# Transposing quantized activations with the DMA instead of TensorE in a two-layer feed-forward block

**Profile.** How to read it: one execution, slowest core, us unless ns; L and a number is a source line. 1 busy time by engine, 2 the same in 40 slices (tenths; PEclk the granted TensorE clock), 3 DMA queues, 4 the chain that set the end, 5 groups by cost and what they waited for, 6 DMA issues and landing times.

```text
span 5126.4 us, 78192 instructions; the slowest of 8 cores (5109.4 to 5126.4 us)
## 1 busy us (share of the span) xinstructions
PE 4613.8 (90%) x27783; PEld 2518.4 (49%) x27783; DVE 3042.5 (59%) x4014; ACT 2474.4 (48%) x2854; POOL 697.9 (14%) x1414
## 2 busy tenths in 40 slices
PE   3489999999999999988888886999999999999999
PEld 3434444444444444446666663444444444444444
DVE  5655555555555555537777775555555555555554
ACT  3444444444444444437777773444444444444443
POOL 0021111111111111100000001111111111111111
PEclk8789999999999999989999997999999999999999
DMA  7511111011111111111222211001100000011000
GB/s 242 161 46 34 35 40 34 34 34 34 34 34 37 39 34 34 34 50 67 87 90 88 83 67 62 34 34 37 39 34 34 34 34 34 34 39 36 34 34 25
DMA packets 69531, 262.07 MB, mean 51 GB/s; under 512 B 7048, under 2 KB 7200, under 8 KB 68896
## 3 DMA queue, kind: packets, MB, share of 16 engines
q1 hardware_dynamic: 69152, 257.07, 14.6%
HBM read 156.38 MB, written 100.66 MB: 50 GB/s over the span
## 4 chain that ended last, share of the span: by engine, by line
PE 58%; issue 14%; DVE 11%; ACT 10%; DVEq 1%; DMA 1%; ACTq 0%; SPq 0%; POOL 0%; POOLq 0%
PE f_po L720 35%; PE f_pm L707 9%; PE g_pg L982 9%; ACT f_sqj L571 3%; DVE f_col L468 3%; ACT f_h L563 2%; PE f_pt L693 2%; ACT f_q2T L587 2%; DVE f_bnb L451 2%; DVE f_bnb L452 1%; DVE g_xnT L853 1%; PE f_pt L681 1%; DVE g_xg L885 1%; ACT g_xnB L908 1%; PE g_to L997 1%
## 5 line engine op out<-in xcount | busy, mean ns | idle before, releaser
L720 PE MATMUL f_po<-w2T,f_q2T 128*128 128x512 fp8e4 x8192 | 1850.6, 379 | 130.6 <-ACT f_q2T L587 130.6
L707 PE MATMUL f_pm<-w1T,f_q1T 128*128 128x512 fp8e4 x8192 | 1818.8, 380 | 9.2 <-ACT f_q1T L579 9.2
L720 PEld LDWEIGHTS f_po<-w2T,f_q2T 128*128 128x128 f16 x8192 | 776.6, 98 | 1036.1 <-issue 188.5
L707 PEld LDWEIGHTS f_pm<-w1T,f_q1T 128*128 128x128 f16 x8192 | 798.4, 98 | 952.7 <-issue 22.4
L563 ACT ACTIVATE f_h<-f_h 128x1024 f32<-128x1024 f32 x512 | 538.2, 1051 | 1058.9 <-DVE f_h L486 1058.9
L486 DVE SCALAR_TENSOR_TENSOR f_h<-f_pm,f_col,f_b1c 128x1024 f32<-128x1024 f32 x512 | 655.5, 1280 | 436.7 <-PE f_pm L707 436.7
L587 ACT ACTIVATE f_q2T<-f_pt 128x1024 f16<-128x1024 f16 x512 | 506.9, 1014 | 711.5 <-PE f_pt L693 711.5
L522 DVE SCALAR_TENSOR_TENSOR f_xb<-f_po,f_col,f_xb 128x1024 f32<-128x1024 f32 x128 | 164.3, 1284 | 1150.5 <-PE f_po L720 1086.6
L493 DVE TENSOR_REDUCE f_col<-f_h 128x1 f32<-128x1024 f32 x512 | 621.8, 1214 | 28.7 <-ACT f_h L563 27.3
L571 ACT ACTIVATE f_sqj<-f_h 128x2048 bf16<-128x2048 f32 x256 | 485.8, 1898 | 0.3
L627 POOL TENSOR_TENSOR f_xb<-f_xb,f_b2c 128x1024 f32<-128x1024 f32 x128 | 301.8, 2358 | 750.3 <-DVE f_xc L462 750.3
(11 more groups left out here) (89 smaller groups left out, 3142.1 us busy)
## 6 DMA issues: line engine op xcount, KB each, us to landing
p_ring<-L_ffn_w SPq DMA_DIRECT2D x80, 512.0 KB, 6.6
f_xb<-L_attn_x SPq DMA_DIRECT2D x64, 512.0 KB, 4.2
xs<-f_xb SPq DMA_DIRECT2D x64, 512.0 KB, 2.8
g_xg<-xs SPq DMA_DIRECT2D x32, 1024.0 KB, 4.9
xs<-g_xg SPq DMA_DIRECT2D x32, 1024.0 KB, 4.0
f_xb<-xs SPq DMA_DIRECT2D x64, 512.0 KB, 3.9
y<-f_xb SPq DMA_DIRECT2D x64, 512.0 KB, 2.9
p_ring<-L_attn_Wa SPq DMA_DIRECT2D x8, 512.0 KB, 4.5
```

Of the source, the lines that this page charges most:

```text
L707: a = t.matmul(pm[i][:, hf * 512:(hf + 1) * 512], q1T[J % 2][:, k * 128:(k + 1) * 128], w1T[:, o:o + 512], start=(k == 0), stop=(k == 7))
L720: a = t.matmul(po[:, n * 512:(n + 1) * 512], q2T[:, fc * 128:(fc + 1) * 128], w2T[:, fc * D + n * 512:fc * D + (n + 1) * 512], start=(fc = ...
```

**Timings so far.**

| what | value |
|---|---|
| time, median of 3 runs | 5134.56 us (5126.26 to 5313.34) |
| profiled execution, its own time | 5128.16 us |
| its span, slowest core | 5126.4 us (cores 5109.4 to 5126.4) |
| TensorE busy | 4613.8 us, 90% |
| VectorE busy | 3042.5 us, 59% |
| ScalarE busy | 2474.4 us, 48% |
| first pass, 300 to 2200 us: TensorE busy, granted clock | 1836.43 of 1900 us, 1.00 |
| store of a tile, 512 KB, issue to landing | 2.8 to 2.9 us |
| load of a tile, 512 KB, issue to landing | 3.9 to 4.2 us |

**Task.**

```python
def act_quant(x):
    scale = 127.0 / jnp.clip(jnp.max(jnp.abs(x), axis=-1, keepdims=True), 1e-05)
    return jnp.clip(jnp.round(x * scale), -128.0, 127.0) / scale

def bitlinear(x, w, b):                       # wq: w rounded to -1, 0, 1 times a scale
    return jnp.einsum('bsd,fd->bsf', act_quant(rmsnorm(x)), weight_quant(w)) + b

def ffn(x):                                   # 1024 -> 4096 -> 1024
    return bitlinear(gelu(bitlinear(x, w1, b1)), w2, b2)

x = x + 0.5 * ffn(layernorm(x))
x = x + gated_recurrence(layernorm(x))
x = x + 0.5 * ffn(layernorm(x))
```

**Patch.** Both transposes move from TensorE to transposing DMA transfers from SBUF to SBUF, issued from the SyncE queue; that of layer two is one transfer of a whole tile (128 x 4096 float16, 1 MB), and layer two's first matmul waits for all of it. VectorE now subtracts the 1536 in place before the transfer, in one pass for layer one (`center1`) and in four for layer two. ScalarE's evictions, the PSUM buffers and the identity matrix in float16 go. TensorE's order is layer one of tile j, then layer two of tile j-1, with nothing between.

```diff
 @blk.sync
+    def q1_transpose(j):
+        J = J0 + j
+        q.wait_ge(s_q1, J + 1)
+        if J >= 2:
+            q.wait_ge(s_mm1, 4 * (J - 1))
+        q.dma_start_transpose(
+            q1T[J % 2][:].rearrange("p (k t) -> p k t", k=8), q1[:]
+        ).then_inc(s_q1T[J % 2], 16)
+
+    def q2_transpose(j):
+        J = J0 + j
+        q.wait_ge(s_q2o, 4 * J + 4)
+        if J >= 1:
+            q.wait_ge(s_mm2, 4 * J)
+        q.dma_start_transpose(
+            q2T[:].rearrange("p (k t) -> p k t", k=32), q2[J % 2][:]
+        ).then_inc(s_q2T, 16)
+
     load(0)
     load(1)
+    q1_transpose(0)
     for j in range(NT + 1):
         if j + 2 < NT:
             load(j + 2)
+        if j >= 1:
+            q2_transpose(j - 1)
+        if j + 1 < NT:
+            q1_transpose(j + 1)
         if j >= 1:
             store(j - 1)
...
 @blk.vector
+    def center1(j):
+        J = J0 + j
+        v.wait_ge(s_q1o, J + 1)
+        v.tensor_single_scalar(q1[:], q1[:], 1536.0,
+                               op=ALU.subtract).then_inc(s_q1, 1)
...
     def quant2(j):
         J = J0 + j
         v.wait_ge(s_sc2, 3 * J + 3)
         if J >= 2:
-            v.wait_ge(s_t2, 4 * (J - 1))
+            wait_q2T(v, J - 2)
         for p in range(4):
             sl = slice(p * 1024, (p + 1) * 1024)
             v.tensor_scalar(q2[J % 2][:, sl], hg[:, sl], col(j, S2), 1536.0,
                             op0=ALU.mult, op1=ALU.add).then_inc(s_q2, 1)
+        for p in range(4):
+            sl = slice(p * 1024, (p + 1) * 1024)
+            v.wait_ge(s_q2, 4 * J + p + 1)
+            v.tensor_single_scalar(q2[J % 2][:, sl], q2[J % 2][:, sl], 1536.0,
+                                   op=ALU.subtract).then_inc(s_q2o, 1)
...
         if cur:
             gmax(j, 0)
             evict1(j, 2)
+        if nxt:
+            center1(j + 1)
+        if cur:
             gmax(j, 1)
             evict1(j, 3)
...
 @blk.scalar
-    q1t_evict(j), q2t_evict(j, g)   # both removed, with their calls
...
 @blk.tensor
-    q1_transpose(j), q2_transpose(j, g)   # both removed, with their calls
...
     def mm2(j, g):
         J = J0 + j
-        t.wait_ge(s_tev, tp2(j, g) + 1)
+        if g == 0:
+            wait_q2T(t, J)
         if g == 0 and J >= 1:
             t.wait_ge(s_out, J)
...
     for j in range(NT + 1):
+        if j < NT:
+            for p in range(4):
+                mm1(j, p)
+        if j >= 1:
+            for g in range(4):
+                mm2(j - 1, g)
```

More of the change, by code:

```diff
@@ L43, in build_program @@
     id_f_in = nc.dram_tensor("ident_f32", [128, 128], F32, kind="ExternalInput").ap()
-    id_h_in = nc.dram_tensor("ident_f16", [128, 128], F16, kind="ExternalInput").ap()
     id_b_in = nc.dram_tensor("ident_bf16", [128, 128], BF16, kind="ExternalInput").ap()
@@ L66, in build_program @@
         ident_b = sb("ident_b", [128, 128], BF16)
-        ident_h = sb("ident_h", [128, 128], F16)
         nhalf = sb("nhalf", [128, 1])
@@ L183, in _ @@
                         q.dma_start(ident_b[:], id_b_in).then_inc(s_const, 16)
-                        q.dma_start(ident_h[:], id_h_in).then_inc(s_const, 16)
                         for i, vin in enumerate((lam_in, ba_in, bx_in)):
@@ L195, in _ @@
                     def _(s):
-                        s.wait_ge(s_const, 96)
+                        s.wait_ge(s_const, 80)
                         s.mul(nident[:], ident_b[:], -1.0).then_inc(s_nid, 1)
@@ L326, in _ @@
                         t.wait_ge(s_nid, 1)
-                        t.wait_ge(s_const, 96)
+                        t.wait_ge(s_const, 80)
                         mean(0)
@@ L362, in build_program @@
         s_q1 = sem("s_q1")
-        s_tev = sem("s_tev")
+        s_q1o = sem("s_q1o")
+        s_q2o = sem("s_q2o")
+        s_q1T = [sem(f"s_q1T{i}") for i in range(2)]
+        s_q2T = sem("s_q2T")
         s_xb2 = sem("s_xb2")
@@ L366, in build_program @@
         s_c2 = sem("s_c2")
-        s_t1 = sem("s_t1")
-        s_t2 = sem("s_t2")
         s_mm1 = sem("s_mm1")
@@ L392, in ffn_phase @@
                 po = ph.enter_context(nc.psum_tensor(f"{name}_po", [128, 1024], F32))
-                pt = [ph.enter_context(nc.psum_tensor(f"{name}_pt{i}", [128, 1024], F16))
-                      for i in range(2)]
                 def col(j, i, n=1):
@@ L400, in ffn_phase, with wait_q1T, wait_q2T @@
                     0, 1, 2, 3, 4, 5, 6, 8, 12, 13, 14, 16, 17, 18)
[L402 to L406, removed]
+                def wait_q1T(eng, J):
+                    eng.wait_ge(s_q1T[J % 2], 16 * (J // 2 + 1))
+                def wait_q2T(eng, J):
+                    eng.wait_ge(s_q2T, 16 * (J + 1))
                 def wait_store(eng, J):
@@ L460, in stats @@
                             if J >= 1:
-                                v.wait_ge(s_q1, J)
+                                v.wait_ge(s_q1o, J)
                             v.tensor_single_scalar(xc[:], x[:], col(j, MEAN),
@@ L526, in _ @@
                         quant1(0)
+                        center1(0)
                         for j in range(NT + 1):
@@ L554, in quant1 @@
                             if J >= 1:
-                                s.wait_ge(s_t1, J)
+                                wait_q1T(s, J - 1)
                             s.activation(q1[:], xc[:], AF.Copy, scale=col(j, S1),
-                                         bias=1536.0).then_inc(s_q1, 1)
+                                         bias=1536.0).then_inc(s_q1o, 1)
                         def gelu(j, p):
@@ L572, in square @@
                                          accum_out=col(j, SQ + hf)).then_inc(s_sq, 1)
[L574 to L588, removed]
                         quant1(0)
-                        q1t_evict(0)
-                        for j in range(NT + 1):
-                            cur, pre, nxt = j < NT, j >= 1, j + 1 < NT
+                        for j in range(NT):
+                            cur, nxt = True, j + 1 < NT
                             if cur:
@@ L601, in _ @@
                                 gelu(j, 2)
[L602 to L605, removed]
                                 gelu(j, 3)
[L607 to L612, removed]
                                 square(j, 1)
@@ L673, in _ @@
                     def _(t):
[L674 to L695, removed]
                         def mm1(j, p):
@@ L700, in mm1 @@
                             if p == 0:
-                                t.wait_ge(s_tev, tp1(j) + 1)
+                                wait_q1T(t, J)
                             if 4 * J + p >= 2:
@@ L724, in mm2 @@
                             a.then_inc(s_mm2, 1)
-                        q1_transpose(0)
                         for j in range(NT + 1):
[L728 to L747, removed]
+                            if j < NT:
[4 more added lines that the diff above has]
+                                    mm2(j - 1, g)
         TW = 256
@@ L1063 @@
         ident_f32=np.eye(128, dtype=np.float32),
-        ident_f16=np.eye(128, dtype=np.float16),
         ident_bf16=np.eye(128).astype(ml_dtypes.bfloat16),
```

**After the run.** Change in run time: -8.0%.

The changed kernel takes 4718.52 us (median), against 5130.73 us for the kernel before in the same comparison: a ratio of 0.9199, 95% interval 0.9178 to 0.922, so 412 us or 8% less. The profiled execution's own time is 4718.67 us, its span 4717.1 us. In some executions, of the kernel before as of the changed one and its variants, the cores of one die or of both show a lower granted clock and the time is up to 13% longer; where nothing else is said, times and ratios are of the other executions.

What follows compares the result with a forecast made beforehand. TensorE, nearly without a break, was taken to bound 128 feed-forward tiles of 31.05 us; 128 x 3.4 = 435 us saved, less about 70 us for fill, drain and small waits, gave 4770 us, range 4700 to 5700.

Steps and rivals of the forecast that it cites:

- What leaves TensorE: Per feed-forward tile, TensorE loses five transpose groups, 2.25 us, and the wait for ScalarE's eviction, 1.03 us; about 3.4 us.
- The new VectorE passes are off the path: Per feed-forward tile, VectorE gains at most five passes of 0.69 us, 3.4 us, ending well before the next first matmul.
- ScalarE's relief: ScalarE's evictions in the feed-forward passes go; the prediction priced only TensorE's wait for them, 1.03 us per tile.
- The 1 MB transfer just fits: Layer two's transfer has about 11 us free under layer one; plain load 4.9 us, store and load add 3 to 5.
- The edges of the passes: Fill and drain of both feed-forward passes and small waits take about 70 us from the 435 us saved.
- The way to the other side: Layer two's transposing transfer is slower than plain: 15 us eats the gain, 20 us gives 5810 us; slower by over 2%, 0.36.

**Why the prediction was right.**

The main cause is shown: TensorE set the time of both feed-forward passes, and the change took 3.43 us of each tile off TensorE, while what it added landed in TensorE's shadow, but for the last tile of each pass. The period fell from 31.05 to 27.62 us; 27.62 us is exactly 2 x 13.81 us, the matmuls of both layers back to back.

- **What leaves TensorE** (forecast: 2.25 us of transposes and 1.03 us of waiting for an eviction, 3.4 us in all by the difference of periods). Right. With transposes of a constant alone put back on TensorE the kernel took 4998.04 us, 280 us more, against 128 x 2.25 = 288, and the period was 29.86 us. With ScalarE's evictions and the old waits put back as well, the period was 31.00 us, so the wait is worth 1.14 us of each tile, and the time 5150.5 to 5151.85 us.
- **The new VectorE passes are off the path** (forecast: up to 0.69 us each, done well before the next tile). Right, and they are cheaper: 0.42 us each, and in one tile of the first pass the four behind quantization end at 1010.44 us, 4.5 us before the next layer one starts at 1014.98 us. What the change added cost nothing inside a tile: with all of TensorE's and ScalarE's old work put back beside it, the kernel was within 0.5% of the one before.
- **ScalarE's relief** was given no price. Right: with its evictions put back alone (601 us of work) the kernel took 4715 to 4718 us, as without.
- **The 1 MB transfer just fits** (forecast: starts 2.5 us into layer one, a plain load's 4.9 us and 3 to 5 us from the store and load beside it, 11 us free). The sum was right, 2.74 us and 8.3 us in the median, with about 2.8 us to spare; but that it came out is in part luck, because its two parts were both off, in opposite directions. The transfer by itself takes 6.9 us, not 4.9 (measured where it was made twice in a row and the second had neither store nor load beside it), and the store and load add 1.4 us, not 3 to 5. In the tiles with the least room hardly anything was to spare: on two of the eight cores TensorE waited 0.2 to 0.3 us in one or two tiles. The queue needs 6.35 us (median) to issue the transfer, where a plain store or load takes 0.33 to 0.38 us. Whether the transfer waits for its issue or the issue for the transfer is not shown. The Trainium skill, "Advanced Engine Details and Errata", X-Bar Transpose, says such transfers are as fast as regular DMAs; the traces here don't agree, 8.3 us, and 6.9 us by itself, against 5.2 us (median) for a plain 1 MB load in another stage of the same program.
- **The edges of the passes** were over-priced (forecast: 70 us for fill, drain and small waits). 128 x 3.43 = 439 us, and 412 were gained, so they cost 27 us. Most of that is the last tile of each pass, where no layer one covers the transfer: TensorE waits 9.70 and 9.72 us, and the layer two behind it takes 16.7 us instead of 13.98, because its first 5 us run at a granted clock of 0.50. That is 2 x 12.4 = 25 us. The 43 us by which the edges were over-priced are most of the 51 us between the 4770 us forecast and the 4718.52 us measured.
- **The way to the other side** (forecast: a transfer of 15 us eats the gain, one of 20 us gives 5810 us) was real, but priced too low. With the transfer made twice the data were there 15.6 us after the first issue in one tile (1553.31 to 1568.96). By the forecast's sum (2.5 us until the transfer starts, the transfer, and 13.8 us of layer two) that is 31.9 us a tile and about 5240 us, 2% slower than before; the kernel was 8% slower (1.0823, interval 1.0769 to 1.0877). What the step left out is TensorE's clock: after waits of mostly 4 to 6 us, layer two began at a low granted clock in 117 of the 128 tiles (0.52 for 5 us in one of them), which cost 225 us in all beside 575 us of waiting.

From the timeline of the kernel after, layer two of the last tile of each pass:

```profile
2047.03 16.68 PE L705 MATMUL f_po<-w2T,f_q2T 128*128 128x512 fp8e4 x64 [9.70 <-DMA f_q2T<-f_q]
...
4695.73 16.70 PE L705 MATMUL f_po<-w2T,f_q2T 128*128 128x512 fp8e4 x64 [9.72 <-DMA f_q2T<-f_q]
```

and two windows of the first of them, its slow part and its full part (us; busy time and count of TensorE, its weight loads, VectorE, ScalarE and GpSimd; then granted clock, DMA share and GB/s):

```profile
2047.00:2052.40 5.40, 5.37 (x13) 1.94 (x14) 0.00 (x0) 0.00 (x0) 0.00 (x0) 0.50 0.00 0
2052.40:2063.00 10.60, 10.60 (x50) 4.81 (x49) 0.00 (x0) 0.00 (x0) 0.00 (x0) 0.99 0.00 0
```

What stays open: whether waiting for the transfer in four pieces would win back the 25 us at the ends of the passes. It was not tried.

**What to carry to other kernels.**

Where one engine is busy without a break, count what leaves that engine, and check what is added only against the shadow that it must land in: start time, landing time and the stretch that covers it, in one tile. Look at the longest of the landings too, not only at the median: here 2.74 + 8.3 us under 13.8 us made a 1 MB transfer free, but single tiles had no room left, and the same transfer made twice turned 8% of gain into 8% of loss. Past the edge, price a wait on TensorE with the slower clock behind it, not by the wait alone.

**What the runs showed of the hardware that was not expected.**

A transposing transfer occupies the issuing queue for long: 6.35 us for 1 MB and 1.23 us for 256 KB in the median, where a plain 512 KB transfer takes 0.33 to 0.38 us to issue. What stands behind it on that queue can be held up: with the 1 MB transfer made twice, the second issue ended at 1553.31 + 13.45 = 1566.76 us, and the next transfer was issued at 1566.92 us.

GpSimd's small operations became slower though nothing of them was changed: its busy time went from 697.9 to 1011.3 us with the same 1414 instructions. In the timeline, before:

```profile
1011.81 0.30 POOL L658 TENSOR_SCALAR f_col<-f_col 128x1 f32<-128x1 f32 x1 [0.24 <-POOL f_col L654]
```

and after:

```profile
1007.31 1.17 POOL L661 TENSOR_TENSOR f_col<-f_col,nhalf 128x1 f32<-128x1 f32 x1
1008.71 1.89 POOL L665 TENSOR_SCALAR f_col<-f_col 128x1 f32<-128x1 f32 x1 [0.24 <-POOL f_col L661]
```

The second of these, on one value per partition, is the one that took 0.30 us before. Now it ends at 1010.60 us, 0.16 us after VectorE's four float16 passes end (1009.01 + 1.43 = 1010.44). With ScalarE's evictions put back alone, GpSimd's chain starts later and the delay moves to another operation:

```profile
1009.05 1.43 DVE L558 TENSOR_SCALAR f_q<-f_q 128x1024 f16<-128x1024 f16 x4
...
1009.29 1.24 POOL L688 TENSOR_TENSOR f_col<-f_col 128x1 f32<-128x1 f32 x1 [10.80 <-ACT f_sqj L620]
...
1011.82 0.30 POOL L698 TENSOR_SCALAR f_col<-f_col 128x1 f32<-128x1 f32 x1 [0.24 <-POOL f_col L694]
```

The chain's first operation, 0.19 us in the kernel before, now stands beside the four passes and takes 1.24 us, to 1010.53, just after they end at 1010.48; the one that took 1.89 us comes behind them and takes 0.30 us again. So what slows GpSimd is to run beside these VectorE passes. The older passes that quantize seem to do it too: L661 above ran beside them (1006.36 to 1009.10 us) and took 1.17 us, where it took 0.55 us before. This fits the Trainium skill, "SBUF — State Buffer", SBUF: two separate sides, by which a GpSimd instruction and a VectorE instruction in a two-port mode (or with two inputs in SBUF) lock each other out of a shared port pair, and the second is blocked for the whole of the first. No row here shows in which mode VectorE ran. The delay cost nothing, since GpSimd's result is used only after layer two.
